# A first-layer segment sum in 49 steps: half of each sum moved by a transfer, one centring product, deeper buffers and another order

### What is the reference?

```python
xw = (x @ W).reshape(n, heads, out_c)
e = leaky_relu(asrc[s] + adst[d], 0.2)          # s, d: edges and self loops
att = softmax of e over the edges of each destination
msg = xw[s] * att[:, :, None]
out = segment_sum(msg, d) + b
mu = out.mean(-1); var = ((out - mu) ** 2).mean(-1)
y = elu((out - mu) * rsqrt(var + 1e-5) * g + b)
# next layer: y @ W2, and its two logits per node
```

### What does the change do?

`run` has 128 partitions instead of 64. The scan writes partitions 0 to 63. A DMA of 64 x 256 floats then copies the sums of the second 256 edges to partitions 64 to 127, and one product with a block-diagonal matrix (`cbd`, 128 x 128) takes the place of the two with `clo` and `chi` (64 x 128). `keep`, `run`, `a` and `b` have three buffers instead of two, `g` two instead of one. On every engine the operations stand in another order and belong to steps further apart. The loops of `run_steps` are written out: 55 iterations of straight code on SyncE, TensorE, ScalarE and VectorE. GpSimd's list is as before, and so is all outside `aggregate1`.

```diff
--- before.py
+++ after.py
@@ -1111,27 +1111,36 @@
     with ph:
         both = [sb(f"both{h}", [P, 4, 2, C]) for h in range(2)]
         msg = [sb(f"msg{h}", [P, 4, C]) for h in range(2)]
-        keep = [sb(f"keep{h}", [C, 512]) for h in range(2)]
-        run = [sb(f"run{h}", [C, 512]) for h in range(2)]
-        a = [sb(f"a{h}", [P, 256]) for h in range(2)]
-        b = [sb(f"b{h}", [P, 256]) for h in range(2)]
-        g = sb("g", [P, 256])
+        keep = [sb(f"keep{h}", [C, 512]) for h in range(3)]
+
+        run = [sb(f"run{h}", [P, 512]) for h in range(3)]
+        a = [sb(f"a{h}", [P, 256]) for h in range(3)]
+        b = [sb(f"b{h}", [P, 256]) for h in range(3)]
+        g = [sb(f"g{h}", [P, 256]) for h in range(2)]
         yT = [sb(f"yT{h}", [P, 256]) for h in range(2)]
-        s_keep = [sem(f"s_keep{h}") for h in range(2)]
+        s_keep, s_low = ([sem(f"{n}{h}") for h in range(3)] for n in ("s_keep", "s_low"))
         (s_both, s_msg, s_fp, s_run, s_h, s_sq, s_var, s_ln, s_rs, s_u, s_e, s_g, s_y, s_xp, s_xc, s_sc
          ) = [sem(n) for n in "s_both s_msg s_fp s_run s_h s_sq s_var s_ln s_rs s_u s_e s_g s_y s_xp s_xc s_sc".split()]
+        ends = STEPS + 6

         with nc.Block() as block:
             @block.sync
             def _(sp):
-                def load(s):
-                    if s.runs():
-                        after_apart(sp, s_run, s.k - 1, v.s_passed)
-                        sp.dma_start(keep[s.odd][:, :], v.same_d[bass.ds(512 * s.k, 512)].unsqueeze(0).to_broadcast([C, 512])
-                                     ).then_inc(s_keep[s.odd], 16)
-
-                load(step(0))
-                run_steps(sp, lambda s: load(s.back(-1)), 3)
+                def load_keep(k):
+                    if 0 <= k < STEPS:
+                        after(sp, s_run, k - 2)
+                        sp.dma_start(keep[k % 3][:, :], v.same_d[512 * k:512 * k + 512].unsqueeze(0).to_broadcast([C, 512])
+                                     ).then_inc(s_keep[k % 3], 16)
+
+                def lower_half(k):
+
+                    if 0 <= k < STEPS:
+                        sp.wait_ge(s_run, k + 1)
+                        sp.dma_start(run[k % 3][C:P, 0:256], run[k % 3][0:C, 256:512]).then_inc(s_low[k % 3], 16)
+
+                for m in range(ends):
+                    load_keep(m)
+                    lower_half(m - 2)

             @block.gpsimd
             def _(pool):
@@ -1145,61 +1154,137 @@

             @block.tensor
             def _(pe):
-                def features(s):
-
-                    if s.runs():
-                        after(pe, s_y, s.k + 1)
-                        after(pe, s_xc, s.k - 1)
+                def turn_messages(k):
+                    if 0 <= k < STEPS:
+                        pe.wait_ge(s_msg, k + 1)
+                        after(pe, s_run, k - 1)
+                        for t in range(4):
+                            z = nc.tensor.transpose(bank[k % 2][0:C, t * P:(t + 1) * P], msg[k % 2][:, t, :], v.ident)
+                        z.then_inc(s_fp, 1)
+
+                def centre(k):
+                    if 0 <= k < STEPS:
+                        pe.wait_ge(s_low[k % 3], 16 * (k // 3 + 1))
+                        after(pe, s_u, k - 1)
+                        nc.tensor.matmul(bank[2 + k % 2][:, 0:256], w("cbd"), run[k % 3][:, 0:256], start=True, stop=True
+                                         ).then_inc(s_h, 1)
+
+                def variances(k):
+                    if 0 <= k < STEPS:
+                        pe.wait_ge(s_sq, k + 1)
+                        after(pe, s_ln, k)
+                        nc.tensor.matmul(bank[4][:, 0:256], w("jbd"), a[k % 3][:, :], start=True, stop=True).then_inc(s_var, 1)
+
+                def features(k):
+
+                    if 0 <= k < STEPS:
+                        pe.wait_ge(s_y, k + 1)
+                        after(pe, s_xc, k - 1)
                         for c in range(2):
-                            t = nc.tensor.matmul(bank[5 + s.odd][:, c * 132:(c + 1) * 132], yT[s.odd][:, c * P:(c + 1) * P],
+                            t = nc.tensor.matmul(bank[5 + k % 2][:, c * 132:(c + 1) * 132], yT[k % 2][:, c * P:(c + 1) * P],
                                                  v.r2[:, :], start=True, stop=True)
                         t.then_inc(s_xp, 1)

-                def body(s):
-                    variance(nc, pe, s.back(1), bank, w, a, s_sq, s_ln, s_var)
-                    message_turn(nc, pe, s, bank, msg, v, s_msg, s_run, s_fp)
-                    centre_halves(nc, pe, s, bank, w, run, s_run, s_u, s_h)
-                    features(s.back(2))
-                run_steps(pe, body, 3)
+                for m in range(ends):
+                    variances(m - 4)
+                    centre(m - 3)
+                    turn_messages(m - 1)
+                    features(m - 5)

             @block.scalar
             def _(act):
                 act.preload_act_table_set("natural_log_exp_and_others")

-                def features(s):
-                    if s.runs():
-                        after(act, s_xp, s.k + 1)
+                def squares(k):
+                    if 0 <= k < STEPS:
+                        act.wait_ge(s_h, k + 1)
+                        after(act, s_y, k - 2)
+                        nc.scalar.activation(a[k % 3][:, :], bank[2 + k % 2][:, 0:256], ACT.Square, bias=v.b1c).then_inc(s_sq, 1)
+
+                def log_variance(k):
+                    if 0 <= k < STEPS:
+                        act.wait_ge(s_var, k + 1)
+                        after(act, s_g, k - 2)
+                        after(act, s_e, k - 2)
+                        nc.scalar.activation(b[k % 3][:, :], bank[4][:, 0:256], ACT.Ln, bias=vec(EPS)).then_inc(s_ln, 1)
+
+                def deviation(k):
+
+                    if 0 <= k < STEPS:
+                        act.wait_ge(s_ln, k + 1)
+                        nc.scalar.activation(b[k % 3][:, :], b[k % 3][:, :], ACT.Exp, scale=-0.5).then_inc(s_rs, 1)
+
+                def elu_exponent(k):
+                    if 0 <= k < STEPS:
+                        act.wait_ge(s_u, k + 1)
+                        nc.scalar.activation(a[k % 3][:, :], b[k % 3][:, :], ACT.Exp, bias=vec(BE1), scale=vec(G1)).then_inc(s_e, 1)
+
+                def features(k):
+                    if 0 <= k < STEPS:
+                        act.wait_ge(s_xp, k + 1)
                         nc.scalar.activation(
-                            v.xw2[:, bass.ds(4 * s.k, 4), 1, 0:66].rearrange("p (h c) n -> p c h n", c=2),
-                            bank[5 + s.odd][:, 0:264].rearrange("p (c h n) -> p c h n", c=2, h=2), ACT.Copy).then_inc(s_xc, 1)
-
-                def body(s):
-                    squares(nc, act, s.back(1), bank, a, v.b1c, s_h, s_y, s_sq)
-                    elu_exp(nc, act, s.back(2), a, b, vec(G1), vec(BE1), s_u, s_e)
-                    features(s.back(3))
-                    norm_scale(nc, act, s.back(1), bank, b, vec(EPS), s_g, s_e, s_var, s_ln, s_rs)
-                run_steps(act, body, 3)
+                            v.xw2[:, 4 * k:4 * k + 4, 1, 0:66].rearrange("p (h c) n -> p c h n", c=2),
+                            bank[5 + k % 2][:, 0:264].rearrange("p (c h n) -> p c h n", c=2, h=2), ACT.Copy).then_inc(s_xc, 1)
+
+                for m in range(ends):
+                    elu_exponent(m - 5)
+                    log_variance(m - 4)
+                    squares(m - 3)
+                    deviation(m - 4)
+                    features(m - 5)

             @block.vector
             def _(dve):
-                def messages(s):
-
-                    if s.runs():
-                        after(dve, s_msg, s.k - 1)
+                def messages(k):
+
+                    if 0 <= k < STEPS:
+                        after(dve, s_msg, k - 1)
                         nc.vector.tensor_tensor(
-                            both[s.odd][:, :, :, :].rearrange("p t n (h c) -> p (t n) h c", h=HEADS),
-                            v.xw2[:, bass.ds(4 * s.k, 4), :, 0:C].rearrange("p t n (h c) -> p (t n) h c", h=HEADS),
-                            v.att[:, bass.ds(4 * s.k, 4), :].rearrange("p t (n h) -> p (t n) h", h=HEADS).unsqueeze(3
+                            both[k % 2][:, :, :, :].rearrange("p t n (h c) -> p (t n) h c", h=HEADS),
+                            v.xw2[:, 4 * k:4 * k + 4, :, 0:C].rearrange("p t n (h c) -> p (t n) h c", h=HEADS),
+                            v.att[:, 4 * k:4 * k + 4, :].rearrange("p t (n h) -> p (t n) h", h=HEADS).unsqueeze(3
                                 ).to_broadcast([P, 8, HEADS, C // HEADS]), ALU.mult).then_inc(s_both, 1)

-                def body(s):
-                    messages(s)
-                    message_sum(nc, dve, s, both, msg, s_both, s_fp, s_msg)
-                    elu_line(nc, dve, s.back(2), b, g, vec(G1), v.be1p, s_u, s_y, s_g)
-                    elu_rows(nc, dve, s.back(2), a, g, yT, s_e, s_g, s_y, s_xp)
```

(45 more changed lines are left out.)

### Where does the old version spend its time?

One profiled execution on the slowest core, in us unless ns is written; L12 is line 12 of the kernel. 1 busy time (PEld: TensorE's weight loads), 2 busy tenths in 40 slices (PEclk: granted clock), 3 DMA queues, 4 the chain that ended last, 5 costly groups with the idle time before them and its releaser, 6 DMA issues. The chain is left out here.

```text
span 2216.3 us, 29180 instructions
## 1 busy us (share of the span) xinstructions
PE 1332.0 (60%) x5777; PEld 904.3 (41%) x5777; DVE 1346.6 (61%) x2743; ACT 939.8 (42%) x2027; POOL 1305.9 (59%) x1279
## 2 busy tenths in 40 slices
PE   3999999999999617777730000177775444444442
PEld 2565566666656404455520000055453333333332
DVE  2799999989999675555520000389996544444443
ACT  1888888888888503333310000045553111111110
POOL 3677777777777204666657777100002777777776
PEclk8999999999999855555555555578876555555555
DMA  2455555565555521111101111022332222222221
GB/s 76 127 176 175 173 178 181 177 174 172 178 172 176 184 72 27 40 42 42 42 22 28 27 26 28 20 67 78 78 77 65 43 46 50 49 48 51 50 49 33
DMA packets 220028, 194.89 MB, mean 88 GB/s; under 512 B 134417, under 2 KB 145549, under 8 KB 219882
## 3 DMA queue, kind: packets, MB, share of 16 engines
q1 hardware_dynamic: 182362, 157.65, 23.7%
q0 software_dynamic: 37632, 36.89, 8.4%
HBM read 92.16 MB, written 111.09 MB: 92 GB/s over the span
## 5 line engine op out<-in xcount | busy, mean ns | idle before, releaser
L1586 POOL DMA_INDIRECT gx_a<-x_table,isrc_a x196 | 188.5, 962 | 357.8 <-DMA isrc_a<-srcx 298.4
L1141 POOL DMA_INDIRECT y_table<-xw,lasti x196 | 202.0, 1031 | 184.4 <-ACT xw L1172 131.7
L1228 PE MATMUL bank<-wts,msg_a 128*64 128x128 f32 x588 | 144.4, 397 | 269.2 <-DVE msg_a L1713 249.5
L627 POOL DMA_INDIRECT xe<-xs,isrc x196 | 205.2, 1047 | 122.9 <-issue 48.0
L1240 DVE TENSOR_TENSOR_SCAN run_a<-keep_a,run_a,bank 64x512 f32<-64x512 f32 x144 | 182.9, 1270 | 122.2 <-PE bank L1228 96.7
L627 POOL DMA_INDIRECT xe<-xt,idst x196 | 200.3, 1022 | 65.5 <-issue 65.5
L1596 POOL DMA_INDIRECT out<-orow_a,ilast_a x196 | 201.4, 1027 | 60.6 <-issue 56.5
L1318 POOL DMA_INDIRECT xw<-y_table,srci x196 | 185.5, 947 | 72.1 <-issue 62.4
L661 PE MATMUL bank<-a,wts 128*128 128x512 f32 x392 | 209.4, 616 | 22.5 <-ACT b L749 18.8
L1228 PEld LDWEIGHTS bank<-wts,msg_a 128*64 128x64 f32 x588 | 84.8, 159 | 322.5 <-issue 279.2
L829 DVE SCALAR_TENSOR_TENSOR b<-bank,col,b 128x512 f32<-128x512 f32 x196 | 145.9, 744 | 37.3 <-ACT b L755 36.1
(11 more groups left out here) (205 smaller groups left out, 3379.0 us busy)
## 6 DMA issues: line engine op xcount, KB each, us to landing
y_table<-yrow SPq DMA_DIRECT2D x98, 268.0 KB, 2.5
xT<-x SPq DMA_DIRECT2D x49, 512.0 KB
out<-orow SPq DMA_DIRECT2D x98, 256.0 KB
x_table<-x1row SPq DMA_DIRECT2D x98, 256.0 KB, 5.4
keep_a<-same_d SPq DMA_DIRECT2D x147, 128.0 KB
xd_d<-xe SPq DMA_DIRECT2D x98, 64.0 KB
ea_s<-ea SPq DMA_DIRECT2D x1, 6272.0 KB, 21.6
xd_a<-xd_d SPq DMA_DIRECT2D x49, 128.0 KB, 2.1
```

Of the source, the lines that this page charges most:

```text
L627: pool.indirect_dma_start(xe[s.odd][:, t, n * ROW:(n + 1) * ROW], None, rows, bass.IndirectOffsetOnAxis(ap=i[s.odd][:, t:t + 1], axis=0)). ...
L1141: pool.indirect_dma_start(v.y_table, bass.IndirectOffsetOnAxis(ap=v.lasti[:, t:t + 1], axis=0), v.xw[:, t, ROW2:2 * ROW2], None, bounds_ch ...
L1228: z = nc.tensor.transpose(bank[s.odd][0:C, t * P:(t + 1) * P], msg[s.odd][:, t, :], v.ident)
L1586: pool.indirect_dma_start(gx[s.odd][:, t, :], None, v.x1_table, bass.IndirectOffsetOnAxis(ap=isrc[s.odd][:, t:t + 1], axis=0)).then_inc(s_ ...
```

### What were the times without the change?

| | |
|---|---|
| median of 3 executions | 2217.51 us (2215.72 to 2218.27) |
| the profiled execution | 2217.94 us |
| its span in the trace | 2216.3 us |
| TensorE matmul busy | 1332.0 us (60%) |
| VectorE busy | 1346.6 us (61%) |
| ScalarE busy | 939.8 us (42%) |
| GpSimd busy | 1305.9 us (59%) |
| mean granted TensorE clock | 0.708 of full |
| first scan's start to last scatter's start of `aggregate1` | 828.3 to 1140.7 us |

### What happened to the run time?

Change in run time: -1.5%.

The changed kernel takes 2183.65 us (median of 4 executions, 2183.05 to 2185.23), the kernel before 2217.85 us (4 executions, 2215.72 to 2218.27) beside it. The ratio is 0.9849, with a 95% interval of 0.9832 to 0.9866: 34.2 us faster.

The account below looks back on a forecast made before the run. GpSimd's scatters were to bound the first layer's sum: 49 x 5.4 = 265 us instead of 295, 30 us less, so 2217.5 - 30 = 2187.5 us. Predicted 2187 us, 8 times in 10 between 2176 and 2206.

Parts of the forecast that it names:

- The limit: GpSimd's four scatters a step in the first layer's sum become the limit: 49 x 5.4 = 265 us.
- the sum: Whole kernel: scatters take 30 us less, nothing behind the phase overlaps it, so 2217.5 - 30 = 2187.5 us.
- bounds of 5.1 and 5.56: GpSimd's four scatters a step: 4 x 1.39 = 5.56 us, at best 4 x (0.97 + 0.30) = 5.1.
- The first scatter: Start of GpSimd's scatters: about the same time as before, since the transfer lengthens the fill and the new order shortens it.
- The front's pace: TensorE near 3.7 us a step plus gaps, ScalarE 2.3; the circle between TensorE and VectorE falls to about 4.5 us.
- VectorE's part: VectorE's work in the first layer's sum: near the same 3.7 us a step as TensorE, with more gaps.
- the circle: TensorE waits 1.4 us a step for VectorE's scan, the scan 1.36 us for TensorE's transposes; this sets the 6.12 us step.
- The way to the slow side that I feared: Transfer's landing and longer in-order chains make a 6.3 us step and later first scatter; about 2228 us; slower: 0.05.
- Straight code that has to be fetched: Fully unrolled instruction streams have to be fetched: part of the slow case of about 2228 us; slower: 0.05.

### Why was the prediction right, and where it was not?

**Main cause.** Before, the step of 6.12 us for 512 edges was a circle between TensorE and VectorE: scan, two centring products, the rest of TensorE's list, transposes, next scan. TensorE ran it at a mean granted clock of 0.56: mostly at the lower of its two levels (0.50 of full, 1.2 GHz), with short stretches at the full one. The new order, with its deeper buffers, makes this front (TensorE, VectorE, ScalarE) faster than GpSimd can scatter, and the clock rises to 1.00 with it: the steps' scans on VectorE start 3.31 us apart instead of 6.12. What sets the phase from then on are 196 indirect DMAs with 1.371 us from start to start (267.3 us over 195), where they took 1.509 us (294.3 over 195). That is 27.0 of the 34.2 us; 5.25 us more are an earlier first scatter, and 2.35 us lie ahead of the phase and are chance. With two of the four scatters of a step left out, the changed kernel took 2082.9 us: the scatters bound it.

**The limit was right, and the sum was near.** I had forecast that GpSimd becomes the limit at 5.4 us a step, that its series takes 265 us, that nothing behind the phase overlaps it, and 2187 us in all. Measured were 5.48 us a step, 267.3 us, 1075.9 us from the last scatter to the end against 1075.6, and 2183.65 us. The gain of 30 us was to come from the scatters alone, which gave 27.0; the fill and the chance ahead of the phase, 7.6 us together, were not in the sum. That the total comes so near is in part luck. So is the 5.4 us, chosen between bounds of 5.1 and 5.56: a scatter takes 1.43 us from start to start beside the busy front (130 us over 91) and 1.30 us after the front has ended (116 over 89), and the measured pace is the mix of the two.

**The first scatter was mis-sized.** I had it at the same time as before. It comes 5.25 us earlier, counted from the phase's first operation (16.0 us instead of 21.3). Two more profiles with the same front as either kernel, one with half of the scatters, one with the old loops written out, gave 15.6 and 21.2 us, so this repeats within 0.4 us. With the new order but both products and no transfer, the fill took 18.6 us. So about half of the 5.25 us belongs to the order, and half came with the transfer and the single product, with which the clock also rose some 8 us sooner, counted the same way. The forecast had the transfer lengthen the fill; that happened in the old order only, where transfer and single product made it 24.3 us.

**The front's pace was wrong, for a reason that I had not seen.** I had reckoned 4.5 us a step, with TensorE at 3.7 us of work, which are durations at the low clock. It got 3.31 us, with TensorE at 86.1 us of work in 130 us, or 2.2 us a step, at 1.00. Nor was VectorE's part right: I had put it at 3.7 us with gaps, where the windows before give 3.4 (139.9 of 250 us at 6.12 us a step). It works 128.5 of 130 us, 3.27 us a step, and is what sets the front's pace now. I named the circle as what sets the step and left out that the clock sets its length. The start of TensorE's first centring product (the first number of a line), from step to step in the kernel before, shows it:

```profile
952.53 0.70 PE L1210 MATMUL bank<-run_a,wts 64*128 64x256 f32 x2 [1.42 <-DVE run_a L1240]
...
957.71 1.22 PE L1210 MATMUL bank<-run_a,wts 64*128 64x256 f32 x2 [1.42 <-DVE run_a L1240]
...
964.08 1.22 PE L1210 MATMUL bank<-run_a,wts 64*128 64x256 f32 x2 [1.42 <-DVE run_a L1240]
```

The first of these two steps begins in a short stretch at the full level and takes 5.18 us, the second, at the low level, 6.37. With the old order kept and two useless products a step put into TensorE's wait for the scan, the clock stayed at 1.00 and the same circle took 4.36 us. With four such products the clock went to 1.00 too, the step to 4.56 us and the kernel to 2176.9 us, 40.8 us faster than before. The clock alone is thus enough to bring the phase to GpSimd's limit. As the scatters cap the gain, this error did not move the forecast time.

**What each part is worth.** The order, deeper buffers and straight code together, with both products and without the transfer, took 2190.9 us, 26.6 us less than before. The order and the deeper buffers were not tried apart. Transfer and single product bring 7.3 us more (2190.91 to 2183.65), of which the profiles show 3.0 in this phase (2.55 in the fill, 0.4 in the series); the rest lies in stretches that the edit doesn't touch. The transfer and the single product alone, in the old order, took 2278.2 us, 60.8 us more: the transfer lands 1.9 us after its issue and TensorE then waits 3.55 us a step. In the new order it lands inside the time that TensorE waits for VectorE anyway, as I had forecast. The way to the slow side that I feared, a circle through the transfer of 6.3 us a step, is real, with 7.39 us, but only in the old order. Straight code that has to be fetched, another part of that fear, costs nothing: with only the loops written out the kernel took 2217.3 us beside 2217.5.

**Does the new order need the clock?** One turn of TensorE's list says no. With the new order and both products, the clock stayed at 0.50 until about 843 us, and TensorE had the whole list of a step by then. The start of its first centring product, the first number of a line:

```profile
838.20 1.22 PE L1168 MATMUL bank<-run_a,wts 64*128 64x256 f32 x2
...
842.92 1.01 PE L1168 MATMUL bank<-run_a,wts 64*128 64x256 f32 x2
```

From one to the next are 4.72 us, without a gap and at the low level. That is below the scatters' 5.48 us, so GpSimd would be the limit at this clock too. It is a single turn of one profile; no run holds the new order at the low clock. So either of the two, the order or the clock, would probably bring the phase to GpSimd's limit by itself, and the changed kernel has both.

**What TensorE did before the clock rose.** In the kernel before it worked 77% of 850 to 1100 us (191.6 of 250 us), with a gap of 1.4 us in each step and some 5 us of work without a gap between them. The clock rose to the full level in about one step of five and fell back within a step's time, as in this row (the third number from the end is the granted clock):

```profile
860.00:870.00 10.00, 7.59 (x25) 5.24 (x26) 6.68 (x12) 3.49 (x8) 6.61 (x8) 0.67 0.14 35
```

In the changed kernel it rose at about 833 us, behind some 4 us without a gap, and stayed at 1.00 though TensorE then worked 66% of the time with a gap of about 1 us a step. With the new order and both products it rose behind 13 us without a gap, and TensorE went on at 77%, at 1.00. With the transfer and the single product in the old order it worked 52% (172.4 of 330 us) and got 0.61, more than the 0.56 at 77%. So neither the share of busy time nor the length of the stretch without a gap orders these runs. That the clock follows how busy TensorE has recently been is what the Trainium skill states, page "TensorE: Matmul & The Clock Gate", section "What's actually happening". The runs with added products agree with it (0.56 with the gaps, 1.00 with two or four products in them). Why the new order with both products holds the full clock at the busy share of the kernel before stays open.

### What carries over to other kernels?

When TensorE waits a little in every step of a loop at the low clock, look at the clock before the order. Its durations at the other level, read from another stage, tell what the circle would be, and a run with useless products in the gap tells it for little work. A transfer put between two engines is free only if its consumer works on another step; inside the circle it cost 1.27 us a step, though it saved a product. And once one engine is found alone at the end of a phase, as GpSimd is here for 116 us, more speed in front of it buys nothing (the front with a scan every 4.56 us belongs to a faster kernel than the one with a scan every 3.31); in the changed kernel the only things left are the time of the first scatter and the length of one.

### What did the runs show of the hardware that I had not expected?

A scatter is slower while VectorE is busy, and it depends on how their operations meet. Groups of GpSimd's scatters, mean ns of one behind the busy us; of the kernel after, from 850 to 980 us and from 990 to 1106 us:

```profile
L1150 POOL DMA_INDIRECT y_table<-xw,lasti x91 | 102.4, 1125 | 27.7 <-issue 27.7
```

```profile
L1150 POOL DMA_INDIRECT y_table<-xw,lasti x89 | 86.5, 972 | 29.8 <-issue 29.8
```

And from 850 to 1050 us, first of the old order with two added products, then with four:

```profile
L1141 POOL DMA_INDIRECT y_table<-xw,lasti x139 | 155.3, 1117 | 45.8 <-issue 45.8
```

```profile
L1141 POOL DMA_INDIRECT y_table<-xw,lasti x151 | 151.6, 1004 | 49.0 <-issue 48.4 <-ACT xw L1178 0.6
```

A scatter takes 972 ns with the front at rest and 1125 ns beside it. The two kernels with added products have almost the same front, at 4.36 and 4.56 us a step, and still 1117 and 1004 ns. That is why the one with four, whose first scatter starts at 844.3 us, has the shorter series: 257.2 us, 10 us less than the changed kernel, which covers more than the 6.8 us between their times. In the timeline of the kernel after, long scatters are those that meet certain VectorE operations, which come out longer too (one `g_a` of 540 ns, the next of 410 to 450):

```profile
950.20 1.36 POOL L1150 DMA_INDIRECT y_table<-xw,lasti  x1 [0.30 <-issue]
...
951.14 0.54 DVE L1270 TENSOR_SCALAR g_a<-b_a,wts,col 128x256 f32<-128x256 f32 x1
...
954.54 0.45 DVE L1270 TENSOR_SCALAR g_a<-b_a,wts,col 128x256 f32<-128x256 f32 x1
...
954.66 0.97 POOL L1150 DMA_INDIRECT y_table<-xw,lasti  x1 [0.30 <-issue]
```

Which operation it is, was not tried, and the rows don't agree on one: with two added products, every scatter over 1.05 us from 850 to 1030 us overlapped a `g_a` (those that did took 1.45 us in the mean, the others 0.97), while in the changed kernel overlap with the product `both_a` parts them better (1.31 against 0.99). The Trainium skill, page "GPSIMD Engine Reference", section "Specifications", says that GpSimd shares its SBUF interfaces with VectorE, with contention when VectorE runs in a two-port mode or reads two operands from SBUF. The rows fit this (1125 against 972 ns), but no run here takes a single operation apart.
